# A fused transformer kernel: top-64 search among exponentials, waits moved between steps, and another order of TensorE's and ScalarE's work

## Chip, cores and metric

The kernel runs on one core of a Trainium2 chip. The metric is device time in microseconds, the median of several executions. All arithmetic is fp32.

## What is computed

Two transformer layers over 32 batches of 256 tokens with 128 channels. The first attention has 16 heads and 64 memory keys in front of the 256 keys. It mixes the heads' scores, masks them causally, keeps the 64 largest of each row, and mixes the probabilities again:

```python
dots = jnp.einsum('bhid,bhjd->bhij', q, k) * SCALE
dots = jnp.einsum('bhij,hk->bkij', dots, pre_proj)
dots = jnp.where(causal[None, None], mask_value, dots)
kth = jax.lax.top_k(dots, TOPK)[0][..., -1:]
dots = jnp.where(dots < kth, mask_value, dots)
attn = jax.nn.softmax(dots, axis=-1)
attn = jnp.einsum('bhij,hk->bkij', attn, post_proj)
out = jnp.einsum('bhij,bhjd->bhid', attn, v)
```

Each sublayer's output is added to its input and normalised. Then come a channel mix with token shift, a second attention (16 heads of 8 channels with rotary embedding, full softmax), and a mixture of 8 experts with one expert per token.

## The kernel before

**Tiling.** A batch has 256 tokens in two tiles of 128 rows. A step handles two heads of the first attention, so a batch has 8 steps (n = 0 to 7), 256 in all. Scores of a step lie in S, 128 rows of 2 x 512 columns: per head 192 columns for the first tile of rows and 320 for the second (64 memory keys and the tokens seen). There are four S buffers, one E (exponentials), one `work`, and two Pr (probabilities).

**Pipeline.** The batches overlap: in one iteration, the first attention works on its batch (flag A), the projections on the next one (P), channel mix and rotary embedding on the one before (F), the second attention on the one before that (B), routing (C), and experts (M, D) after it. The order on each engine is written out by hand in its function `step`; semaphores couple the engines. VectorE, ScalarE, GpSimd and TensorE each run all steps in that order.

**The search for the 64th largest.** Two corrections estimate a threshold with some 56 scores above it. They rest on ScalarE's counts of signs (`count`, L828, twice a step) and GpSimd's small operations (`first_correction`, L524, `second_correction`, L537). In step n:
- VectorE counts the scores above the threshold (`count_above`, L978). This writes into `work` a large negative number where a score is above and 0 elsewhere, and the row's sum into `above`.
- GpSimd adds S to `work` (`below`, L484, operation at L488), which leaves only the scores below the threshold, and computes from the count at which rank the wanted score stands among them (`rank_rows`, L490). Rows whose rank is outside 0 to 15 are flagged in `missed`.
- VectorE takes the 16 largest of `work` with MAX8 and MATCH_REPLACE8 (`upper_eight`, L989, per head, `lower_eight`, L1001), and chooses the one at the rank (`choose_kth`, L1007).
- TensorE sums the flags over the rows (a product into the bank "miss", L1627); VectorE reads that (`count_missed`, L1035). If one is set, `all_eights` (L1016) searches from scratch.
- `keep` (L1074) writes E where S is at least the 64th largest, with the row's sum, and the reciprocal follows (L1081). `flush` (L1105) then waits for all of the step's own operations and resets the counter dve_did.
- GpSimd normalises Pr one step later (`normalise`, L552), TensorE transposes it (`turn_probs`, L1418), ScalarE copies it out (`probs_out`, L786), TensorE applies it (`attend`, L1430).

**VectorE's other work** in a step: `max1_of` (L967, second attention's maxima, from PSUM), `sum_sizes` (L1055), `maxima` (L1060), batch work. At step 7 `choose_tiles` (L1162) decides which two tiles of tokens the experts take next, one after the other.

**TensorE's order in a step** (L1606): `project` (keys and values, L1405, banks pg and pu), the batch's work of this step, the wait for the second attention's exponentials and their transposition (`turn_probs1`, L1457, operation at L1462), the scores of step n + 3 (`scores`, L1397, in the same two PSUM banks as pg and pu), the miss product, the wait for ScalarE's copies of the transposed exponentials (`probs1_taken`, L1465), the second attention's next scores (`scores1`, L1387, operation at L1392, in the two banks that these copies set free), `turn_probs`, `attend1` (L1471), `attend`.

**ScalarE's order in a step** (L853): `scores_out`, `probs_out`, the first count of signs for step n + 1, the exponentials of step n (`exp_scores`, L818), those of the second attention (`exp1`, L756), the copies of keys and values (`keys_out`, `values_out`), the batch's copies, the copies of the transposed second-attention exponentials (`probs1_out`, L812), the second count of signs.

**GpSimd's order in a step** (L640): `probs_kept` (frees S and E once `keep` is done), `spread_keys` (L580, at steps 7 and 0), `below` of the first head, `first_correction`, `below` of the second, `rank_rows`, `normalise`, `mask`, `second_correction`, `first_guess`; at step 4 the indirect DMA of output rows (`write_rows`, L600), at step 6 that of the routed rows (`scatter_rows`, L620).

## Time and profile before

| | us |
|---|---|
| median of 3 runs | 4328.11 (4327.43 to 4334.99) |
| profiled execution | 4330.88 |
| its span | 4329.2 |

| engine | busy us | share |
|---|---|---|
| TensorE | 3794.3 | 88% |
| VectorE | 3687.9 | 85% |
| ScalarE | 3140.1 | 73% |
| GpSimd | 2459.3 | 57% |

The time is that of the execution, the span runs from its first to its last instruction. Busy is time in which the engine's instructions run, without waits. The profile calls TensorE's products PE, VectorE DVE, ScalarE ACT and GpSimd POOL; a letter q behind the name is that engine's queue. The steps of the first attention fill the span from about 190 to 4010 us; setup is ahead of them and a tail of experts behind them. The mean granted TensorE clock is 0.945 of full speed. The profile leaves numbers out of names, so the second attention's exponentials E1 are "E" there as well (L762, L1462).

### The profile page before, as it was taken

The page shows a single profiled execution, that of the slowest core. Times are in us where ns is not written, and L with a number is a line of the kernel's source. Part 1 is how long each engine was busy: PE and PEld are TensorE (multiplying, and loading weights), DVE is VectorE, ACT ScalarE, POOL GpSimd, SP SyncE. Part 2 cuts the span into 40 slices and gives each one's busy share as a digit, 9 for nine tenths or more (in the row PEclk, how much of TensorE's full clock was granted, in tenths as well). Part 3 has the DMA queues.
Part 4 walks back from the last instruction along what each step waited for, and adds up shares of the span by engine and source line. Part 5 has one row for each costly group of instructions (what it writes and reads, how often), then busy time and mean ns, then how long its engine had stood idle before and what let it go on. Part 6 is the DMA issues. An engine that isn't in the chain of part 4 may idle for free. (4 is left out here: it accounts for less than half of the span.)

```text
span 4329.2 us, 104248 instructions
## 1 busy us (share of the span) xinstructions
PE 3794.3 (88%) x25678; PEld 3125.4 (72%) x25678; DVE 3687.9 (85%) x13316; ACT 3140.1 (73%) x9004; POOL 2459.3 (57%) x5855
## 2 busy tenths in 40 slices
PE   7878889999999999989979999999999999988756
PEld 5466777777777777777767777777777777776645
DVE  2499999999999999999999999999999999898323
ACT  0467888888887788888768778888878888776321
POOL 0266666666666666666656666666666666566222
PEclk9899999999999999999989999999999999998865
DMA  1000000000000000000000000000000000000013
GB/s 37 4 4 4 4 6 17 17 19 19 18 19 18 19 10 16 18 19 18 19 16 19 15 11 18 18 18 19 18 19 18 19 15 10 17 18 17 28 48 90
DMA packets 53772, 82.04 MB, mean 19 GB/s; under 512 B 9308, under 2 KB 40418, under 8 KB 52996
## 3 DMA queue, kind: packets, MB, share of 16 engines
q1 hardware_dynamic: 48132, 64.79, 5.1%
q0 software_dynamic: 4864, 9.00, 0.7%
q8 instruction: 230, 3.77, 0.4%
q14 instruction: 546, 4.47, 0.4%
HBM read 64.78 MB, written 10.10 MB: 17 GB/s over the span
## 5 line engine op out<-in xcount | busy, mean ns | idle before, releaser
L488 POOL TENSOR_TENSOR work<-work,S 128x512 f32<-128x512 f32 x512 | 652.0, 1274 | 752.1 <-POOLq L527 405.5
L1462 PE MATMUL bank<-ident,E 128*128 128x128 f32 x4096 | 582.3, 302 | 225.2 <-PEq L1374 225.2
L1462 PEld LDWEIGHTS bank<-ident,E 128*128 128x128 f32 x4096 | 540.6, 213 | 258.0 <-issue 257.2
L984 DVE SCALAR_TENSOR_TENSOR work<-S,threshold,taken 128x192 f32<-128x192 f32 (+1 forms) x1024 | 579.5, 603 | 79.7 <-DVEq L982 79.6
L1427 PE MATMUL bank<-ident,Pr 128*128 128x128 f32 x4096 | 557.5, 289 | 61.5 <-PEq L1374 61.2
L1427 PEld LDWEIGHTS bank<-ident,Pr 128*128 128x128 f32 x4096 | 499.2, 197 | 154.4 <-issue 154.4
L716 ACT ACTIVATE PT<-bank 128x512 f32<-128x512 f32 x512 | 305.7, 597 | 381.5 <-ACTq L790 381.1
L558 POOL TENSOR_SCALAR Pr<-Pr,rsumA 128x192 f32<-128x192 f32 (+1 forms) x1024 | 497.1, 501 | 79.0 <-POOLq L501 77.1
L1401 PE MATMUL bank<-keys,xT 128*128 128x192 f32 (+1 forms) x2048 | 503.0, 390 | 17.2 <-PEq L1374 17.0
L835 ACT ACTIVATE signs<-S,neg_t 128x192 f32<-128x192 f32 (+1 forms) x1024 | 507.9, 508 | 4.8 <-ACTq L831 4.5
L835 ACT ACTIVATE signs<-S,fit 128x192 f32<-128x192 f32 (+1 forms) x1024 | 504.5, 496 | 3.3 <-ACTq L831 3.2
L716 ACT ACTIVATE E1T<-bank 128x512 f32<-128x512 f32 x512 | 306.7, 611 | 271.9 <-ACTq L815 271.3
L762 ACT ACTIVATE E<-bank,negmax 128x256 f32<-128x256 f32 x1024 | 398.0, 470 | 145.5 <-ACTq L759 143.2
L825 ACT ACTIVATE E<-S,neg_top 128x192 f32<-128x192 f32 (+1 forms) x1024 | 434.6, 496 | 66.9 <-ACTq L822 66.9
L1077 DVE SCALAR_TENSOR_TENSOR Pr<-S,kth,E 128x192 f32<-128x192 f32 (+1 forms) x1024 | 438.1, 484 | 9.0
L998 DVE MATCH_REPLACE8 work<-window,work 128x192 f32<-128x192 f32 (+1 forms) x1024 | 411.1, 409 | 0.0
L1401 PEld LDWEIGHTS bank<-keys,xT 128*128 128x128 f32 x2048 | 357.8, 199 | 66.4 <-issue 27.9
L994 DVE MAX8 window<-work 128x8 f32<-128x192 f32 (+1 forms) x1024 | 381.7, 414 | 22.5 <-DVEq L992 22.4
L1440 PE MATMUL acc_bank<-vals,PT 128*128 128x128 f32 x3072 | 388.3, 276 | 0.8 <-PEq L1438 0.8
L972 DVE TENSOR_REDUCE negmax<-bank 128x2 f32<-128x512 f32 x512 | 328.5, 682 | 51.9 <-DVEq L971 51.9
L1440 PEld LDWEIGHTS acc_bank<-vals,PT 128*128 128x128 f32 x3072 | 366.6, 193 | 1.6 <-issue 1.6
L1392 PE MATMUL bank<-keys,qT 32*128 32x256 f32 x2048 | 293.9, 403 | 71.8 <-PEq L1374 71.8
(226 smaller groups left out, 7997.5 us busy)
## 6 DMA issues: line engine op xcount, KB each, us to landing
wst<-experts_dram SPq DMA_DIRECT2D x70, 578.0 KB, 4.0
vals<-experts_dram SPq DMA_DIRECT2D x10, 578.0 KB, 4.4
xs<-sorted_dram SPq DMA_DIRECT2D x70, 65.0 KB, 2.4
xload<-L_attn_x_dram SPq DMA_DIRECT2D x32, 128.0 KB, 2.1
xres<-L_attn_x_dram SPq DMA_DIRECT2D x32, 128.0 KB, 2.1
out_dram<-yout,ids_i POOLq DMA_INDIRECT x80, 2.4
sorted_dram<-xrow,slot_i POOLq DMA_INDIRECT x64, 2.4
keys<-sorted_dram SPq DMA_DIRECT2D x10, 65.0 KB, 2.5
```

Source lines behind the costliest of these rows:

```text
L488: pool.tensor_tensor(work[:, h, :], work[:, h, :], S[n % AHEAD][:, h, :], ALU.add).then_inc(below_ready, 1)
L558: last = pool.tensor_scalar(probs, probs, rsumA[m % 2][:, u:u + 1], 1.0, ALU.mult, ALU.mult)
L716: return act.activation(dst, src, ACT.Copy, **kw)
L825: last = act.activation(E[:, h, c0:c1], S[n % AHEAD][:, h, c0:c1], ACT.Exp, bias=negmax[n % AHEAD][:, h, t:t + 1])
L835: last = act.activation(signs[:, h, c0:c1], S[m % AHEAD][:, h, c0:c1], ACT.Sign, bias=neg_t[:, u:u + 1], accum_out=out[:, u:u + 1])
L984: last = dve.scalar_tensor_tensor(out=work[:, h, c0:c1], in0=S[n % AHEAD][:, h, c0:c1], scalar=threshold[:, u:u + 1], in1=taken[:, 0:1].br ...
L998: dve.match_replace(work[:, h, c0:c1], window[:, u, 0:8], work[:, h, c0:c1], -BIG).then_inc(dve_did, seq.up())
L1077: dve.scalar_tensor_tensor(out=Pr[n % 2][:, PROBS[h][u % T]:PROBS[h][u % T] + c1 - c0], in0=S[n % AHEAD][:, h, c0:c1], scalar=kth[:, u:u + ...
L1401: last = pe.matmul(b[:, c0:c1], xT[:, t * P:(t + 1) * P], keys_flat[:, m, KEYS[h][t][0]:KEYS[h][t][1]], start=True, stop=True)
L1427: last = pe.matmul(b[:, j * P:(j + 1) * P], Pr[prev][:, c0:c0 + P], ident[:, :], start=True, stop=True)
L1440: last = pe.matmul(acc[:, t, :], PT[:, i, :], v, start=False, stop=last_of_batch and i in (5, 7), skip_group_check=True)
L1462: last = pe.matmul(b[:, (2 * jt + t) * P:(2 * jt + t + 1) * P], E1[:, t, h, jt * P:(jt + 1) * P], ident[:, :], start=True, stop=True)
```

## The change

- **Exponentials' search.** The count becomes `count_under`: one tensor_scalar per unit that writes 1 where a score is under the threshold and 0 elsewhere, and its sum. GpSimd's `below` multiplies that by E in place of adding S, so it waits for the exponentials too. The largest are searched among exponentials, and `keep` compares E with the 64th largest exponential. There are two E buffers; S is given back in `below`.
- **Moved waits.** VectorE uses two counters, one for even and one for odd steps, each settled in the next step after its counts. `count_missed` stands ahead of `choose_tiles`, and the bank "miss" is given back within `lower_eight`.
- **Tile choice.** `choose_tiles` takes both tiles at once from tables of twice the size.
- **GpSimd.** The second `spread_keys` moves from step 0 to step 2, `write_rows` from step 4 to 3, `scatter_rows` from step 6 to 5.
- **ScalarE.** Exponentials of step n go ahead of the first count of signs; the copy of xT to the beginning of step 5; the copies of keys and values ahead of `exp1`.
- **TensorE.** `scores` goes ahead of the wait for E1 and `turn_probs1`.

Left out of the diff are declarations, semaphores renamed, and the routing tables (for each expert two start positions, one for a first and one for a second tile).

```diff
...
         work = sb("work", P, 2, W0 + W1)
-        E = sb("E", P, 2, W0 + W1)
+        E = [sb(f"exps{i}", P, 2, W0 + W1) for i in range(2)]
         Pr = [sb(f"Pr{i}", P, 2 * (W0 + W1)) for i in range(2)]
...
-                pool.wait_ge(above_ready, 1)
-                pool.sem_inc(above_ready, -1)
-                pool.tensor_tensor(work[:, h, :], work[:, h, :], S[n % AHEAD][:, h, :], ALU.add).then_inc(below_ready, 1)
+                pool.wait_ge(E_ready, 1)
+                pool.sem_inc(E_ready, -1)
+                pool.wait_ge(under_ready, 1)
+                pool.sem_inc(under_ready, -1)
+                if h == 1:
+                    pool.sem_inc(S_free, 1)
+                pool.tensor_tensor(work[:, h, :], work[:, h, :], E[n % 2][:, h, :], ALU.mult).then_inc(below_ready, 1)
...
-                pool.tensor_scalar(rank[:, :], above[:, :], 1 / TAKEN * -1.0, float(TOPK - 1), ALU.mult, ALU.add).then_inc(pool_did, seq.up())
+                pool.tensor_tensor(rank[:, :], under[:, :], seen_less[:, :, :].rearrange("p h t -> p (h t)"), ALU.add).then_inc(pool_did, seq.up())
                 pool.wait_ge(pool_did, seq.n)
...
                 pool.sem_inc(kept_ready, -1)
-                pool.sem_inc(S_free, 1)
                 pool.sem_inc(E_free, 1)
...
                     spread_keys(0)
-                if n == 0 and "B" in on:
+                if n == 2 and "B" in on:
                     spread_keys(P // 2)
...
                     normalised(x2, x2pre, 3, x2_ready)
-                if n == 4 and "D" in on:
+                if n == 3 and "D" in on:
                     write_rows()
-                if n == 6 and "C" in on:
+                if n == 5 and "C" in on:
                     scatter_rows()
...
             act.sem_inc(S_free, AHEAD)
-            act.sem_inc(E_free, 1)
+            act.sem_inc(E_free, 2)
...
                     for t, (c0, c1) in enumerate(COLS):
-                        last = act.activation(E[:, h, c0:c1], S[n % AHEAD][:, h, c0:c1], ACT.Exp, bias=negmax[n % AHEAD][:, h, t:t + 1])
-                last.then_inc(E_ready, 1)
+                        last = act.activation(E[n % 2][:, h, c0:c1], S[n % AHEAD][:, h, c0:c1], ACT.Exp, bias=negmax[n % AHEAD][:, h, t:t + 1])
+                    last.then_inc(E_ready, 1)
...
                     scores_out(n + 2)
+                if n == 5 and "P" in on:
+                    copy(xT[:, :], xT_next[:, :]).then_inc(xT_ready, 1)
                 if live(it, n, -2):
                     probs_out()
+                if "A" in on:
+                    exp_scores(n)
                 if live(it, n, 1):
                     count(n + 1, guessed, fit[(n + 1) % 2][:, 0, :], signsum[0])
-                if "A" in on:
-                    exp_scores(n)
                 if n == 0 and "C" in on:
...
                     values1_out(0)
-                if "B" in on:
-                    exp1()
                 if ("A" if n == 0 else "P") in on:
...
                     values_out(STEPS * (turn + (n > 0)) + (n - 1) % STEPS)
+                if "B" in on:
+                    exp1()
                 outs = []
...
                     outs += [xsT_ready, bank_free[BANK["mt"]]]
-                if n == 5 and "P" in on:
-                    copy(xT[:, :], xT_next[:, :]).then_inc(xT_ready, 1)
                 if n == 5 and "F" in on:
...
-            def count_above(n, h):
+            def count_under(n, h):
...
                 for u, _, c0, c1 in units[2 * h:2 * h + 2]:
-                    last = dve.scalar_tensor_tensor(out=work[:, h, c0:c1], in0=S[n % AHEAD][:, h, c0:c1], scalar=threshold[:, u:u + 1],
-                                                    in1=taken[:, 0:1].broadcast_to([P, c1 - c0]), op0=ALU.is_ge, op1=ALU.mult,
-                                                    accum_out=above[:, u:u + 1])
-                last.then_inc(above_ready, 1)
+                    last = dve.tensor_scalar(work[:, h, c0:c1], S[n % AHEAD][:, h, c0:c1], threshold[:, u:u + 1], 0.0,
+                                             ALU.is_lt, ALU.add, accum_out=under[:, u:u + 1])
+                last.then_inc(under_ready, 1)
...
-            def lower_eight(got):
+            def lower_eight(got, counted):
...
                     dve.max(window[:, u, 8:WINDOW], work[:, h, c0:c1]).then_inc(dve_did, seq.up())
+                    if u == 0:
+                        dve.wait_ge(dve_did, counted)
+                        dve.sem_inc(bank_free[BANK["miss"]], 1)
...
                 for r in range(TOPK // 8):
-                    src = S[n % AHEAD] if r <= 1 else work
+                    src = E[n % 2] if r <= 1 else work
                     if r > 0:
...
-            def repair(n, counted):
-
-                dve.wait_ge(dve_did, counted)
-                dve.sem_inc(bank_free[BANK["miss"]], 1)
+            def repair(n):
+
                 dve.wait_ge(rank_ready, 1)
...
-                dve.wait_ge(E_ready, 1)
-                dve.sem_inc(E_ready, -1)
                 dve.wait_ge(P_free, 1)
...
                 for u, h, c0, c1 in units:
-                    dve.scalar_tensor_tensor(out=Pr[n % 2][:, PROBS[h][u % T]:PROBS[h][u % T] + c1 - c0], in0=S[n % AHEAD][:, h, c0:c1],
-                                             scalar=kth[:, u:u + 1], in1=E[:, h, c0:c1], op0=ALU.is_ge, op1=ALU.mult,
+                    dve.scalar_tensor_tensor(out=Pr[n % 2][:, PROBS[h][u % T]:PROBS[h][u % T] + c1 - c0], in0=E[n % 2][:, h, c0:c1],
+                                             scalar=kth[:, u:u + 1], in1=E[n % 2][:, h, c0:c1], op0=ALU.is_ge, op1=ALU.mult,
                                              accum_out=psumA[:, u:u + 1]).then_inc(dve_did, seq.up())
...
             def flush():
-                if seq.n:
-                    dve.wait_ge(dve_did, seq.n)
-                    dve.sem_inc(dve_did, -seq.reset())
+                for i in range(2):
+                    if seqs[i].n:
+                        dve.wait_ge(dve_dids[i], seqs[i].n)
+                        dve.sem_inc(dve_dids[i], -seqs[i].reset())
+
+            def settle(i):
+
+                if seqs[i].n:
+                    dve.wait_ge(dve_dids[i], seqs[i].n)
+                    dve.sem_inc(dve_dids[i], -seqs[i].reset())
...
+                both = backlog[:, :, :].rearrange("p i e -> p (i e)")
+                dve.tensor_tensor(backlog[:, :, :], arrived.unsqueeze(1).broadcast_to([P, 2, EXP + 1]), done, ALU.subtract).then_inc(dve_did, seq.up())
+                dve.wait_ge(dve_did, seq.n)
+                dve.max(longest[:, :], both).then_inc(dve_did, seq.up())
+                dve.wait_ge(dve_did, seq.n)
+                dve.tensor_tensor(taken_up[:, :, :], both.unsqueeze(1).broadcast_to([P, T, 2 * (EXP + 1)]),
+                                  longest[:, 0:T].unsqueeze(2).broadcast_to([P, T, 2 * (EXP + 1)]), ALU.is_equal).then_inc(dve_did, seq.up())
+                dve.wait_ge(dve_did, seq.n)
                 for q in range(T):
-                    dve.tensor_tensor(backlog[:, :], arrived, done, ALU.subtract).then_inc(dve_did, seq.up())
-                    dve.wait_ge(dve_did, seq.n)
-                    dve.tensor_reduce(longest[:, :], backlog[:, :], AX.X, ALU.max).then_inc(dve_did, seq.up())
-                    dve.wait_ge(dve_did, seq.n)
-                    dve.tensor_scalar(taken_up[:, :], backlog[:, :], longest[:, 0:1], None, ALU.is_ge).then_inc(dve_did, seq.up())
-                    dve.wait_ge(dve_did, seq.n)
-                    dve.tensor_tensor(found[:, :, :], starts, taken_up[:, :].unsqueeze(1).broadcast_to([P, 2, EXP + 1]),
+                    dve.tensor_tensor(found[:, q, :, :], starts, taken_up[:, q, :].unsqueeze(1).broadcast_to([P, 2, 2 * (EXP + 1)]),
                                       ALU.mult).then_inc(dve_did, seq.up())
-                    dve.wait_ge(dve_did, seq.n)
-                    dve.tensor_reduce(begin[:, :], found[:, :, :], AX.X, ALU.add).then_inc(dve_did, seq.up())
-                    dve.scalar_tensor_tensor(out=done[:, 0:EXP], in0=taken_up[:, 0:EXP], scalar=float(P), in1=done[:, 0:EXP],
-                                             op0=ALU.mult, op1=ALU.add).then_inc(dve_did, seq.up())
-                    dve.wait_ge(dve_did, seq.n)
-                    dve.tensor_copy(begin_i[:, i, 2 * q:2 * q + 2], begin[:, :]).then_inc(dve_did, seq.up())
-                    dve.wait_ge(dve_did, seq.n)
+                dve.tensor_reduce(tiles_of[:, :], taken_up[:, :, :].rearrange("p q (i e) -> p e (q i)", i=2), AX.X, ALU.add).then_inc(dve_did, seq.up())
+                dve.wait_ge(dve_did, seq.n)
+                dve.tensor_reduce(begin[:, :, :], found[:, :, :, :], AX.X, ALU.add).then_inc(dve_did, seq.up())
+                dve.scalar_tensor_tensor(out=done[:, :, 0:EXP], in0=tiles_of[:, 0:EXP].unsqueeze(1).broadcast_to([P, 2, EXP]), scalar=float(P),
+                                         in1=done[:, :, 0:EXP], op0=ALU.mult, op1=ALU.add).then_inc(dve_did, seq.up())
+                dve.wait_ge(dve_did, seq.n)
+                dve.tensor_copy(begin_i[:, i, :], begin[:, :, :].rearrange("p q k -> p (q k)")).then_inc(dve_did, seq.up())
+                dve.wait_ge(dve_did, seq.n)
                 dve.sem_inc(begin_ready, 1)
...
             def step(it, n, on, turn):
+                nonlocal seq, dve_did
+                seq, dve_did = seqs[n % 2], dve_dids[n % 2]
                 last_batch = isinstance(it, int) and it == nb + 2
...
                 if "A" in on:
-                    count_above(n, 0)
+                    count_under(n, 0)
                 if "B" in on:
...
                 if "A" in on:
-                    count_above(n, 1)
+                    count_under(n, 1)
+                settle((n + 1) % 2)
                 if live(it, n, 1):
...
                     turned_part(qT, slice(P // 2, P), 0).then_inc(kT_ready, 1)
+                if "A" in on:
+                    count_missed()
+                    counted = seq.n
                 if n == STEPS - 1 and "C" in on and not last_batch:
...
                 if "A" in on:
-                    count_missed()
-                    counted = seq.n
-                    lower_eight(got)
-                    repair(n, counted)
+                    lower_eight(got, counted)
+                    repair(n)
                     probs_wanted()
...
                     keep(n)
-                flush()
...
             iterations(dve, iteration)
+            flush()
             pad_rows()
...
                 batch_work(n, on)
-                if "B" in on:
-                    pe.wait_ge(E1_ready, 1)
-                    pe.sem_inc(E1_ready, -1)
-                    give_bank("s1_1")
-                    turn_probs1()
                 if live(it, n, 3):
...
                         scores((n + 3) % STEPS, h)
+                if "B" in on:
+                    pe.wait_ge(E1_ready, 1)
+                    pe.sem_inc(E1_ready, -1)
+                    give_bank("s1_1")
+                    turn_probs1()
                 if "A" in on:
...
```

## Rows read from the trace of the kernel before

**Rows 1.** The page's busy line: busy us, share, instructions.

```profile
PE 3794.3 (88%) x25678; PEld 3125.4 (72%) x25678; DVE 3687.9 (85%) x13316; ACT 3140.1 (73%) x9004; POOL 2459.3 (57%) x5855
```

**Rows 2.** Groups by line and form, VectorE: busy us, mean ns, idle before.

```profile
L984 DVE SCALAR_TENSOR_TENSOR work<-S,threshold,taken 128x320 f32<-128x320 f32 x512 | 362.8, 709 | 0.0
...
L1077 DVE SCALAR_TENSOR_TENSOR Pr<-S,kth,E 128x320 f32<-128x320 f32 x512 | 281.6, 550 | 0.0
L984 DVE SCALAR_TENSOR_TENSOR work<-S,threshold,taken 128x192 f32<-128x192 f32 x512 | 254.4, 497 | 79.7 <-DVEq L982 79.6
...
L1077 DVE SCALAR_TENSOR_TENSOR Pr<-S,kth,E 128x192 f32<-128x192 f32 x512 | 213.9, 418 | 9.0
```

**Rows 3.** Timeline, VectorE, start of a step 0: start us, duration us, instruction, idle before.

```profile
2440.59 0.42 DVE L984 SCALAR_TENSOR_TENSOR work<-S,threshold,taken 128x192 f32<-128x192 f32 x1 [0.26 <-DVEq L982]
...
2440.93 2.23 DVE L984 SCALAR_TENSOR_TENSOR work<-S,threshold,taken 128x320 f32<-128x320 f32 x1
```

**Rows 4.** Timeline, GpSimd, the same stretch.

```profile
2440.92 1.90 POOL L587 TENSOR_TENSOR keys<-kT,routing 64x1024 f32<-64x1024 f32 x1
```

**Rows 5.** Timeline, VectorE, choosing tiles in step 7.

```profile
2432.72 0.39 DVE L1165 TENSOR_TENSOR backlog<-routing 128x9 f32<-128x9 f32 x1
...
2435.55 0.23 DVE L1178 CAST begin_i<-begin 128x2 int32<-128x2 f32 x1
2436.03 0.15 DVE L1038 TENSOR_REDUCE missed_n<-bank 1x1 int32<-1x4 f32 x1 [0.26 <-DVEq L1037]
```

**Rows 6.** TensorE's steps 6 and 0 as stretches; sum over a batch's eight.

```profile
core 0: us, PE busy (x) PEld busy (x) DVE busy (x) ACT busy (x) POOL busy (x), PEclk, DMA share, GB/s
...
2409.67:2425.99 16.32, 14.90 (x95) 12.34 (x93) 15.89 (x50) 11.27 (x33) 12.17 (x26) 0.90 0.03 10
...
2440.32:2457.85 17.53, 15.86 (x108) 13.67 (x107) 16.27 (x56) 12.59 (x36) 9.58 (x23) 0.90 0.04 10
sum 119.50, PE 110.61 PEld 92.42 DVE 112.27 ACT 96.72 POOL 75.47; mean PE 13.83 PEld 11.55 DVE 14.03 ACT 12.09 POOL 9.43
```

**Rows 7.** Waits, TensorE, 2336 to 2456 us: us in total, times, longest.

```profile
PE bank L1462 <- PEq L1374: 5.4, 4, 1.6
PE bank L1392 <- PEq L1374: 1.8, 3, 0.7
PE bank L1427 <- PEq L1374: 0.8, 2, 0.4
PE bank L1627 <- PEq L1374: 0.7, 1, 0.7
```

**Rows 8.** Timeline, TensorE, a step 2.

```profile
2353.82 0.61 PE L1409 MATMUL bank<-xT_next,A_all 128*128 128x128 f32 x4
...
2357.10 2.02 PE L1462 MATMUL bank<-ident,E 128*128 128x128 f32 x16 [0.94 <-PEq L1374]
2358.96 1.89 PE L1401 MATMUL bank<-keys,xT 128*128 128x192 f32 x8
2360.79 0.19 PE L1627 MATMUL bank<-missed,ones 128*1 128x4 f32 x2
2360.91 1.13 PE L1392 MATMUL bank<-keys,qT 32*128 32x256 f32 x8
```

**Rows 9.** Timeline, ScalarE, the same step.

```profile
2350.64 0.45 ACT L835 ACTIVATE signs<-S,fit 128x192 f32<-128x192 f32 x1
...
2352.94 1.71 ACT L825 ACTIVATE E<-S,neg_top 128x192 f32<-128x192 f32 x4 [0.23 <-ACTq L822]
2355.09 1.57 ACT L762 ACTIVATE E<-bank,negmax 128x256 f32<-128x256 f32 x4 [0.45 <-ACTq L759]
2356.53 0.61 ACT L716 ACTIVATE keys<-bank 128x512 f32<-128x512 f32 x1
...
2359.25 0.60 ACT L716 ACTIVATE E1T<-bank 128x512 f32<-128x512 f32 x1 [0.30 <-ACTq L815]
```

**Rows 10.** Timeline, GpSimd, the same step.

```profile
2353.95 1.27 POOL L488 TENSOR_TENSOR work<-work,S 128x512 f32<-128x512 f32 x1 [1.56 <-POOLq L527]
```

**Rows 11.** Timeline, TensorE, in the tail of the run.

```profile
4153.28 1.95 PE L1462 MATMUL bank<-ident,E 128*128 128x128 f32 x16
4156.25 1.06 PE L1477 MATMUL pv_bank<-E1T,vals 128*32 128x256 f32 x8 [1.01 <-PEq L1468]
```

**Rows 12.** Timeline, ScalarE, the same stretch.

```profile
4155.36 0.60 ACT L716 ACTIVATE E1T<-bank 128x512 f32<-128x512 f32 x1 [0.16 <-ACTq L815]
```

62 lines of the change are left out of this document (33 added, 29 removed).

## Prediction

> **What bounds the kernel now.** I read the page's busy shares first, then VectorE's timeline, then TensorE's waits. VectorE is busy 85% and TensorE 88% of the span [rows 1], so both have to be followed. The 256 steps (32 batches of 8) repeat closely: one batch, from 2338.35 to 2457.85 us, takes 119.5 us [rows 6]. In it VectorE never waits long. It pauses 0.26 us ahead of every step's first count, and its other losses are counts that last 2.23 us where 0.55 is usual [rows 3]. TensorE does wait: 5.4 us a batch for the second attention's exponentials (the wait ahead of L1462), and 3.3 us in three smaller groups [rows 7]. So VectorE sets the pace, with TensorE not far behind. I worked the sum against the profiled execution, 4330.88 us around a span of 4329.2; the median of the runs is 2.8 us lower, which I take off at the end.
>
> **VectorE: what it loses.** (1) The count at L984 reads two SBUF tensors. Its mean is 709 ns (320 columns) and 497 (192), against 550 and 418 for the operation of the same kind and shape at L1077 [rows 2]: 512 x 0.159 + 512 x 0.079 = 122 us over the run. The long ones coincide with GpSimd's tensor operations: 2.23 us from 2440.93, beside a 1.90 us GpSimd product from 2440.92 [rows 3, 4]. The new count has one tensor input and a constant. I take it to cost what L1077's clean form costs and not to be held. No row shows this form with an accumulator: below, it could save half the columns' time, about 0.1 to 0.17 us each; above, it keeps the 122 us. (2) The pause of 0.26 us follows the wait for the step's last operation (flush) [rows 3]. Two counters let the next step start behind it; with the usual 0.04 us of overlap that is 0.3 x 256 = 77 us. The settling wait that is added is on operations one step old, with a count queued behind it: nothing. (3) Choosing tiles takes 2432.72 to 2435.78, 3.06 us [rows 5], in 14 operations. The new form has 9, at the same 0.2 us from start to start about 1.85: 1.2 x 31 = 37 us. Altogether 236 us, or in the batch above 119.5 to about 112 us if VectorE stayed the bound.
>
> The Trainium skill ("VectorE: DVE Perf Modes", the perf-mode tier table) lets fp32 tensor_scalar between SBUF tensors run two elements a cycle, and says that such a mode holds GpSimd's port too ("SBUF — State Buffer", Who interferes with whom). That page excepts the form that writes its accumulator. By the first rule alone the counts would get shorter and the 122 us of holding would stay; by the exception they keep their length and the holding goes. No run here shows it, and my sum follows L1077's row.
>
> **Exponentials and GpSimd.** GpSimd's product in `below` now needs the exponentials, where the sum at L488 needed only the scores. ScalarE used to run four sign counts from 2350.64 and then four exponentials from 2352.94 to 2354.65, after the sum at 2353.95 had begun [rows 9, 10]. With exponentials first they start near 2350.6 and end near 2352.3. That covers it in most steps; the wait for a free buffer (0.23 us here) goes with the second one. The sign counts end some 1.7 us later, and GpSimd's first correction with them, but the second half's product starts only behind the count of that half, so I give this nothing. If the cover were gone, each us of delay beyond about 2 us would stop VectorE at its first maxima, with everything behind them. The two spread_keys, output-row and scatter moves shift GpSimd work of 2 to 4 us between steps. GpSimd is busy 57% [rows 1]: nothing, and at the worst 1 us in two steps of a batch. The DMA issues move with them on GpSimd's queue; they land an iteration before their readers.
>
> **TensorE and ScalarE: the new order.** Here I see a cost. Before: project, batch work, turn E1 (16 products, 1.86 us to the next start), scores (1.83 us), miss, then the second attention's scores at L1392 [rows 8]. ScalarE copies the turned E1 out while TensorE does the scores: its second copy runs from 2359.25 to 2359.85 [rows 9], and L1392 starts at 2360.91 with no wait. After: scores, turn E1, miss, L1392. L1392 needs both banks back from ScalarE, and only the miss product (0.12 us) lies between. The end of the run shows this turn-round uncovered: TensorE stands 1.01 us between the last turning product and the first product that needs the copies [rows 11], of which the copy takes 0.60 us [rows 12]. L1392 takes two banks more (about 0.2 us) and has the miss as cover (0.12): 1.05 us a step, 8.4 us a batch. Bounds: 0.3 us (copy half covered) and 1.2.
>
> What it gets for that: the wait for E1 is filled by the scores. TensorE starts the turn 0.44 us after ScalarE's last exponential ends (2356.66 to 2357.10) [rows 8, 9]. In the new order ScalarE's key and value copies (0.48 us from start to start) come first. Counted from the step's first product (2353.82), values can be copied near +1.9, E1 is done near +4.0 and TensorE could start turning at +4.45. Its own queue reaches that point at +3.6 plus the batch work of the step. Only the steps with under 0.9 us of batch work wait: 0.45, 0.7 and 0.2 us, 1.35 a batch.
>
> TensorE's batch then: 119.5 less the waits of 8.7 [rows 7], less what the lower clock costs. Two of the eight steps ran at a mean clock of 0.90, 16.32 and 17.53 us long [rows 6], so they lost about a tenth of each, 3.4 us. That leaves 107.4 us of work at full clock. Add 8.4 and 1.35: 117.2. I take the slow stretch of the last of these steps as gone, since the 1.57 us wait there goes, and keep the other (1.6): 118.8 us a batch. This is above VectorE's 112, so **TensorE becomes the bound** and most of the 236 us turns into waits of VectorE for the miss product. That wait stands ahead of choosing tiles now, so that at step 7 nothing covers it any more.
>
> **The sum.** 119.5 - 118.8 = 0.7 us for each of the 27 full batches: 19 us. In the first five batches the second attention is missing or TensorE has less to do, and VectorE's own saving shows, about 3 us each: 15. The tail gets shorter tile choices, mostly beside other work: 5. 4331 - 39 = 4292, less 2.8 for the median: about **4288**.
>
> **Rivals.**
> A, VectorE stays the bound. If the turn-round is covered (its lower bound 0.3 us a step gives TensorE 111 to 113 us a batch), the 236 us show: 4331 - 236 = 4095. At step 7 the miss product may cost back 0.6 to 1.5 us a batch, so 4095 to 4140. For it: TensorE's 8.7 us of waits a batch follow VectorE. Against it: the 1.01 us of rows 11.
> B, the saving and the turn-round cancel, and both slow stretches stay: 117.2 + 3.4 = 120.6 in place of 119.5 in the 27 batches, plus 30, less the 20 of start and tail: 4338, around no change.
> C, slower: each step now has a hole of 1 us in TensorE, and the clock falls more often for it. The deciding point is a clock loss of more than 3 us a batch, above the 117.2. With two more slow stretches (3.4 us) than now: 117.2 + 6.8 = 124.0, 4.5 x 27 = 122 more, less 20: 4430. For it: the lower clock followed steps with waits. Against: after the wait of 0.94 us before L1462 the turning products took their usual 2.02 us [rows 8].
> D, the count is still held by GpSimd (the 122 us stay on VectorE). VectorE then needs about 116 us a batch and TensorE stays the bound: near the forecast.
>
> **Chances.** My forecast, a TensorE bound between 116.5 and 120 us a batch (4235 to 4325), 0.50, D in it; A 0.22; B 0.13; C 0.15. The range of eight in ten reaches into A and C: 4105 to 4370. A measurement of this kernel can tell about 0.2% (8.7 us) from no change: faster by more 0.64, within it 0.14, slower by more 0.22.
>
> **What would show it.** Right: a wait of 0.9 to 1.2 us ahead of L1392's product in nearly every step, near none ahead of the E1 transposes, VectorE waiting 1 to 3 us for the miss product at steps 3 and 7, and counts of 0.42 and 0.55 us without long ones. Wrong: no wait ahead of L1392's product and a batch of 112 us (A); the granted clock lower in more than two steps of a batch (C); VectorE waiting at its first maxima for GpSimd, which would mean that the exponentials come too late.

## The result, and the profile after

The changed kernel takes **4494.25 us** (median of 4 runs, 4485.22 to 4510.93), the kernel before 4331.55 in the runs beside it. The ratio is 1.0379, with a 95% interval of 1.0345 to 1.0413: slower by 163 us, where I had forecast 40 us faster. The time also lies outside my range of 4105 to 4370.

The busy line of the page, to be read beside [rows 1]:

```profile
PE 3917.4 (87%) x25678; PEld 3262.1 (73%) x25678; DVE 3546.3 (79%) x13116; ACT 3154.2 (70%) x9004; POOL 2509.2 (56%) x5856
```

VectorE does 142 us less work, as it should. TensorE runs the same 25678 products and is busy for 123 us longer. The same products took longer, so look at the clock: its mean is 0.915, against 0.945 before.

The waits of TensorE over the whole run (us in total, times, longest us):

```profile
PE bank L1411 <- PEq L1393: 271.2, 256, 1.5
PE bank L1646 <- PEq L1393: 90.7, 130, 2.1
PE bank L1481 <- PEq L1393: 41.9, 76, 2.6
PE bank L1446 <- PEq L1393: 27.3, 22, 2.2
```

L1411 is the second attention's scores (L1392 before). They wait in every one of the 256 steps, 1.06 us each in the mean. I call this wait the hole. L1646 is the miss product (L1627 before); it now waits too. L1481 is the E1 transposes (L1462 before), whose wait is mostly gone. The same view of before:

```profile
PE bank L1462 <- PEq L1374: 225.2, 168, 3.2
PE bank L1392 <- PEq L1374: 71.8, 95, 1.6
PE bank L1427 <- PEq L1374: 61.2, 72, 2.4
...
PE bank L1627 <- PEq L1374: 22.5, 31, 3.2
```

So 381 us in these four places became 431, 50 us more; other waits shrank a little, and over the whole span TensorE's idle time grew by 37 us (534.9 to 571.8). With the 123 us of longer products that is the 160 us by which the span grew. The longer products are the larger part. The groups of TensorE by line and form from 1900 to 3500 us, with the mean ns of one product, first of before, then of after:

```profile
L1462 PE MATMUL bank<-ident,E 128*128 128x128 f32 x1680 | 237.8, 301 | 88.8 <-PEq L1374 88.8
L1427 PE MATMUL bank<-ident,Pr 128*128 128x128 f32 x1680 | 222.4, 283 | 17.2 <-PEq L1374 17.2
...
L1477 PE MATMUL pv_bank<-E1T,vals 128*32 128x256 f32 x840 | 111.0, 385 | 0.0
```

```profile
L1446 PE MATMUL bank<-ident,Pr 128*128 128x128 f32 x1616 | 264.1, 331 | 0.4 <-PEq L1393 0.2
L1481 PE MATMUL bank<-ident,E 128*128 128x128 f32 x1622 | 199.9, 276 | 9.8 <-PEq L1393 9.8
...
L1496 PE MATMUL pv_bank<-E1T,vals 128*32 128x256 f32 x808 | 120.4, 424 | 0.0
L1411 PE MATMUL bank<-keys,qT 32*128 32x256 f32 x808 | 115.0, 398 | 105.4 <-PEq L1393 105.4
...
L1646 PE MATMUL bank<-missed,ones 128*1 128x4 f32 x202 | 19.4, 166 | 28.8 <-PEq L1393 28.8
```

The transposes of Pr went from 283 to 331 ns and the products of attend1 from 385 to 424. These are the two groups that come right behind L1411. The E1 transposes, which before stood behind the longest wait, went the other way, from 301 to 276. The scores of the first attention, ahead of the hole, take 432 ns (320 columns) against 437. One step shows why. Its timeline on TensorE, from the last two of the 16 E1 transposes on, and the same stretch in slices of 1 us (columns: slice, length, TensorE busy and its products, granted clock, DMA share, GB/s):

```profile
2409.82 0.39 PE L1481 MATMUL bank<-ident,E 128*128 128x128 f32 x2
2410.81 0.19 PE L1646 MATMUL bank<-missed,ones 128*1 128x4 f32 x2 [0.60 <-PEq L1393]
2411.86 1.13 PE L1411 MATMUL bank<-keys,qT 32*128 32x256 f32 x8 [0.86 <-PEq L1393]
2412.92 3.04 PE L1446 MATMUL bank<-ident,Pr 128*128 128x128 f32 x16
2415.89 1.68 PE L1496 MATMUL pv_bank<-E1T,vals 128*32 128x256 f32 x8
```

```profile
2410.00:2411.00 1.00, 0.40 (x4) 1.00 0.00 0
2411.00:2412.00 1.00, 0.14 (x2) 1.00 0.00 0
2412.00:2413.00 1.00, 1.00 (x9) 1.00 0.00 0
2413.00:2414.00 1.00, 1.00 (x8) 0.89 0.00 0
2414.00:2415.00 1.00, 1.00 (x7) 0.50 0.03 8
2415.00:2416.00 1.00, 1.00 (x7) 0.50 0.02 8
2416.00:2417.00 1.00, 1.00 (x6) 0.50 0.00 0
2417.00:2418.00 1.00, 1.00 (x8) 0.90 0.00 0
```

TensorE stood for 0.60 and 0.86 us. In the slice from 2413 the clock falls, stays at 0.50 (1.2 GHz) for the next three, and rises again. The 16 records of the transposes take 3.04 us in place of 2.0. Not every step pays: the three steps behind this one ran at 1.00, though the first two had a hole of 1.20 us and the third three waits of 0.47, 0.60 and 0.71. In slices of 1 us from 1900 to 3500 us, 46 such slow stretches follow the holes of 101 steps, where before there were 18 in 105 steps, three of them twice as long (one slow stretch behind a wait of about 20 us, which every kernel has here, is left out of both).

The hole itself is the turn-round of [rows 11]. TensorE and ScalarE in another step:

```profile
2440.98 1.95 PE L1481 MATMUL bank<-ident,E 128*128 128x128 f32 x16
2442.16 0.60 ACT L722 ACTIVATE E1T<-bank 128x512 f32<-128x512 f32 x1 [3.56 <-ACTq L821]
2442.86 0.19 PE L1646 MATMUL bank<-missed,ones 128*1 128x4 f32 x2
2443.05 0.60 ACT L722 ACTIVATE E1T<-bank 128x512 f32<-128x512 f32 x1 [0.30 <-ACTq L821]
...
2444.25 1.13 PE L1411 MATMUL bank<-keys,qT 32*128 32x256 f32 x8 [1.20 <-PEq L1393]
```

Between the last E1 transpose (end at 2442.93) and the scores (2444.25) TensorE has nothing but the miss product. It waits for ScalarE's second copy, which ends at 2443.65. ScalarE was not late with other work: it had stood 3.56 us ahead of the first copy.

VectorE, groups over the whole run, against [rows 2]:

```profile
L991 DVE TENSOR_SCALAR_CACHE_REDUCE work<-S,threshold 128x320 f32<-128x320 f32 x512 | 277.8, 543 | 0.1
...
L991 DVE TENSOR_SCALAR_CACHE_REDUCE work<-S,threshold 128x192 f32<-128x192 f32 x512 | 209.0, 408 | 53.8 <-DVEq L989 53.8
...
L1000 DVE MAX8 window<-work 128x8 f32<-128x192 f32 x512 | 182.3, 356 | 133.2 <-DVEq L998 132.3
```

The counts (L991) are no longer stretched beside GpSimd: 543 and 408 ns in the mean, and none of the 1024 takes over 564. The first maxima (L1000) wait 132 us for GpSimd's product; the old order and b_new_order below tell what that means.

### The profile page after: what moved, and what is told of

Read it like the earlier page. It is cut to its first block and busy times, and to the rows that moved or that the text cites. A ratio compares the mean times of both kernels' runs of the same rounds, so it can differ in the third digit from the quotient of the medians.

```text
span 4489.2 us, 104305 instructions
## 1 busy us (share of the span) xinstructions
PE 3917.4 (87%) x25678; PEld 3262.1 (73%) x25678; DVE 3546.3 (79%) x13116; ACT 3154.2 (70%) x9004; POOL 2509.2 (56%) x5856
## 5 line engine op out<-in xcount | busy, mean ns | idle before, releaser
L495 POOL TENSOR_TENSOR work<-work,exps 128x512 f32<-128x512 f32 x512 | 653.3, 1276 | 594.5 <-POOLq L492 547.5
L1446 PE MATMUL bank<-ident,Pr 128*128 128x128 f32 x4096 | 700.7, 341 | 27.5 <-PEq L1393 27.3
L1446 PEld LDWEIGHTS bank<-ident,Pr 128*128 128x128 f32 x4096 | 639.9, 246 | 111.1 <-issue 111.1
L1481 PEld LDWEIGHTS bank<-ident,E 128*128 128x128 f32 x4096 | 499.7, 195 | 107.1 <-issue 84.6
L1481 PE MATMUL bank<-ident,E 128*128 128x128 f32 x4096 | 518.0, 281 | 42.0 <-PEq L1393 41.9
L1411 PE MATMUL bank<-keys,qT 32*128 32x256 f32 x2048 | 296.3, 403 | 271.2 <-PEq L1393 271.2
L1420 PE MATMUL bank<-keys,xT 128*128 128x192 f32 (+1 forms) x2048 | 496.6, 385 | 13.2 <-PEq L1393 11.6
L991 DVE TENSOR_SCALAR_CACHE_REDUCE work<-S,threshold 128x192 f32<-128x192 f32 (+1 forms) x1024 | 448.4, 475 | 53.9 <-DVEq L989 53.8
L1000 DVE MAX8 window<-work 128x8 f32<-128x192 f32 (+1 forms) x1024 | 383.8, 416 | 133.3 <-DVEq L998 132.3
L1082 DVE SCALAR_TENSOR_TENSOR Pr<-exps,kth 128x192 f32<-128x192 f32 (+1 forms) x1024 | 440.0, 485 | 9.0
L831 ACT ACTIVATE exps<-S,neg_top 128x192 f32<-128x192 f32 (+1 forms) x1024 | 433.5, 497 | 2.0 <-ACTq L828 2.0
L1411 PEld LDWEIGHTS bank<-keys,qT 32*128 32x128 f32 x2048 | 197.4, 187 | 293.8 <-issue 293.2
L1420 PEld LDWEIGHTS bank<-keys,xT 128*128 128x128 f32 x2048 | 343.9, 191 | 68.0 <-issue 26.1
```

Of the source, the lines that this page charges most:

```text
L495: pool.tensor_tensor(work[:, h, :], work[:, h, :], E[n % 2][:, h, :], ALU.mult).then_inc(below_ready, 1)
L831: last = act.activation(E[n % 2][:, h, c0:c1], S[n % AHEAD][:, h, c0:c1], ACT.Exp, bias=negmax[n % AHEAD][:, h, t:t + 1])
L991: last = dve.tensor_scalar(work[:, h, c0:c1], S[n % AHEAD][:, h, c0:c1], threshold[:, u:u + 1], 0.0, ALU.is_lt, ALU.add, accum_out=under[: ...
L1082: dve.scalar_tensor_tensor(out=Pr[n % 2][:, PROBS[h][u % T]:PROBS[h][u % T] + c1 - c0], in0=E[n % 2][:, h, c0:c1], scalar=kth[:, u:u + 1], ...
L1411: last = pe.matmul(b[i][:, t * TOK:(t + 1) * TOK], qT[rows, t * P:(t + 1) * P], keys1[rows, n % 4, :], start=True, stop=True)
L1420: last = pe.matmul(b[:, c0:c1], xT[:, t * P:(t + 1) * P], keys_flat[:, m, KEYS[h][t][0]:KEYS[h][t][1]], start=True, stop=True)
```

## The experiments

All ratios are against the kernel before on the same chip, whose median was between 4329 and 4335 us. Kernels built from the changed one keep its line numbers, or are shifted by one or two.

### Putting the order back, and the order alone

**a_old_order** is the change with the old order of two blocks on TensorE and of two on ScalarE.

```diff
+                if "B" in on:
+                    exp1()
                 if ("A" if n == 0 else "P") in on:
                     keys_out((n - 1) % STEPS)
                     values_out(STEPS * (turn + (n > 0)) + (n - 1) % STEPS)
-                if "B" in on:
-                    exp1()
...
+                if "B" in on:
+                    pe.wait_ge(E1_ready, 1)
+                    pe.sem_inc(E1_ready, -1)
+                    give_bank("s1_1")
+                    turn_probs1()
                 if live(it, n, 3):
...
                     for h in range(2):
                         scores((n + 3) % STEPS, h)
-                if "B" in on:
-                    pe.wait_ge(E1_ready, 1)
-                    pe.sem_inc(E1_ready, -1)
-                    give_bank("s1_1")
-                    turn_probs1()
```

> The changed kernel with TensorE's turn of E1 again ahead of the scores, and ScalarE's second-attention exponentials again ahead of the copies of keys and values; all else stays changed. Theory 1 (the new order costs: a hole of 1.2 us between the turn of E1 and the second attention's next scores, 271 us over the run, and a lower clock for it): the hole goes, VectorE is the bound with its savings, 4095 to 4160 us, granted clock near 0.945 or above. Rival (the search among exponentials costs: GpSimd's product and correction wait for ScalarE, and VectorE for them): still 4440 us or more, with VectorE's waits ahead of its first maxima near 130 us.

Measured: 4230.96 us, ratio 0.977 (0.9747 to 0.9793). The order costs 263 us, and the rest of the change saves 98, well short of the 236 that I had priced. The time lies between my two ranges: the hole was the loss, as theory 1 says, but the savings are smaller than I took them for.

**b_new_order** is the kernel before with the new order of these blocks and the earlier copy of xT, and nothing else: the diff above read the other way round, and

```diff
                 if live(it, n, 2):
                     scores_out(n + 2)
+                if n == 5 and "P" in on:
+                    copy(xT[:, :], xT_next[:, :]).then_inc(xT_ready, 1)
```

> The kernel before with only the order changed: scores ahead of the turn of E1 on TensorE; copies of keys and values ahead of the second attention's exponentials and the copy of xT at the start of step 5 on ScalarE. Theory 1: slower than before by about as much as the change, 4450 to 4550 us, a wait of about 1.2 us ahead of the second attention's scores in each step, clock near 0.915. Rival: near 4331 us, 4300 to 4350, since TensorE has slack behind VectorE.

Measured: 4486.36 us, ratio 1.0365 (1.0344 to 1.0387), clock 0.923. Its wait ahead of the second attention's scores, from 1900 to 3500 us:

```profile
PE bank L1392 <- PEq L1374: 97.3, 100, 1.4
```

The order by itself costs 157 us in the old kernel: the loss comes without the exponentials' search. VectorE's wait at its first maxima comes without it too. In the same stretch it is 6.7 us before, 38.2 in the changed kernel and 36.7 here. I had named this wait as the sign that the exponentials come too late. It appeared, and by itself it does not mean that.

### One engine's order at a time

**a_pe_old** has the second part of a_old_order's diff alone (TensorE), **a_act_old** the first part alone (ScalarE).

> The changed kernel with TensorE's order alone put back (wait for E1 and its transposes ahead of scores); ScalarE still copies keys and values ahead of E1's exponentials. Theory 1, TensorE's order carries the whole cost: near a_old_order, 4225 to 4300; what is above 4231 is the exponentials' delay of 0.48 us in the steps where TensorE waits for them (44 of about 109 in the middle of a_old_order), up to 0.4 x 0.48 x 256 = 50 us. Rival, the two orders share the cost: 4330 to 4400.

> The changed kernel with ScalarE's order alone put back (E1's exponentials ahead of the copies of keys and values). TensorE's scores need the banks that these copies free, so they may wait for them. Theory 1 (TensorE's order carries the cost): 4490 to 4560, with waits ahead of scores in place of those ahead of E1's transposes. Rival, ScalarE's order carries it: 4230 to 4350.

| TensorE's order | ScalarE's order | us | ratio (95% interval) |
|---|---|---|---|
| old | old (a_old_order) | 4231 | 0.977 (0.9747 to 0.9793) |
| old | new (a_pe_old) | 4362 | 1.0082 (1.0065 to 1.0099) |
| new | old (a_act_old) | 4551 | 1.0501 (1.0484 to 1.0519) |
| new | new (after) | 4494 | 1.0379 (1.0345 to 1.0413) |

TensorE's order carries most, but for a_pe_old the rival held: the two share the cost, with 131 us for ScalarE's order. The reason stands in its TensorE waits from 1900 to 3500 us:

```profile
PE bank L1481 <- PEq L1393: 120.8, 92, 2.4
```

In a_old_order it was less than half:

```profile
PE bank L1481 <- PEq L1393: 53.1, 44, 1.5
```

I had counted the later exponentials only where TensorE already waited; it now waits for them in 92 steps of 105, and 131 us are 0.51 a step. With TensorE's new order the sign turns: with E1's exponentials ahead of the copies, the scores (L1420) have to wait for their banks, and the new ScalarE order is 57 us better. The wait in a_act_old from 1900 to 3500 us; the change has 0.7 us there:

```profile
PE bank L1420 <- PEq L1393: 24.7, 28, 1.5
```
The two orders have to be judged together; TensorE's is the one that costs on either line (320 and 132 us).

### Filling the hole with work that is there

**a_fill** moves the transposes of Pr ahead of the scores of the second attention.

```diff
+                if live(it, n, -1):
+                    turn_probs((n - 1) % 2)
                 if "B" in on:
                     probs1_taken()
...
                     scores1((n + 1) % STEPS)
-                if live(it, n, -1):
-                    turn_probs((n - 1) % 2)
```

> The changed kernel with one more move: TensorE turns the first attention's probabilities (2 us) between the miss product and the second attention's next scores, where the hole is. Theory 1: the hole of 1.2 us goes, 8 x 1.2 = 9.6 us a batch, and the clock rises, 4494 - 260 - up to 100: 4130 to 4250 us. Rival: the wait moves ahead of the turned probabilities, as they come from GpSimd: 4440 to 4500 us.

Measured: 4403.85 us, ratio 1.018 (1.0156 to 1.0205). It gives back 90 us of the 263 and lies between my two ranges. L1411 no longer waits, but the transposes do, for their own banks: ahead of L1446 stand 99.1 us in 126 waits from 1900 to 3500 us, in place of 0.2. By the code, the transposes need banks 4 and 5, and the miss product, which now stands directly ahead, has taken bank 5 until VectorE has read it; bank 4 can still be held by a copy of ScalarE. No run tells these two apart. The cover had a wait of its own.

### Filling it with idle products: the price of the clock

**a_busy_hole** keeps the hole, but TensorE multiplies the identity by itself 8 times in it. Results are not used.

```diff
+                if "B" in on:
+                    hole = take_bank("pt_0")
+                    for _ in range(8):
+                        pe.matmul(hole[:, 0:P], ident[:, :], ident[:, :], start=True, stop=True)
+                    give_bank("pt_0")
                 if "B" in on:
                     probs1_taken()
```

> The changed kernel with 8 unused products (identity by identity, 128 columns, about 0.9 us) in the hole, ahead of the second attention's next scores. They give no useful result and shorten no chain. Theory 1 with the clock as a part of the cost: granted clock back to 0.94 or above, 100 to 150 us less, 4345 to 4400 us. If the hole costs by its length alone: clock 0.915 still, 4494 us or up to 40 more.

Measured: 4515.24 us, ratio 1.0431 (1.0411 to 1.0451), with the clock up from 0.915 to 0.969. At first sight that acquits the clock. But the products in the hole took far more than the hole, as the group of that kernel from 1900 to 3500 us shows (100 steps):

```profile
L1650 PE MATMUL bank<-ident 128*128 128x128 f32 x1600 | 203.0, 280 | 8.1 <-PEq L1393 8.0
```

That is 2.03 us a step in a hole of 1.06. The run gained by the clock and lost it again by length. It matches neither of my two cases and tells nothing apart. The same kernel with 4 and with 2 products does:

> The changed kernel with 4 products of the identity in the hole ahead of the second attention's scores, in place of the 8 of a_busy_hole. The 8 took 2.03 us a step (203.0 us in 100 steps), about twice the hole of 1.06 us that they filled, so that run could not tell a cost of the clock from one of length. Four should take 1.0 us, what the hole takes anyway. Theory 1, the hole costs twice, once as idle time and once by a lower clock on the products behind it (TensorE's busy time per step is 14.2 us in the changed kernel, 13.3 with the hole filled): the idle part stays, the clock part goes, 4494 less 0.75 us x 256 is about 4300, between 4250 and 4340. Theory 2, a loop between TensorE and ScalarE sets the step whatever the clock: 4480 to 4530.

> As a_hole4 with 2 products, 0.5 us in a hole of 1.06: they cannot lengthen the step. Theory 1 (clock): the remaining wait of about 0.55 us per step lets the clock fall in some steps only, 4300 to 4420. Theory 2 (loop): no gain, 4480 to 4510.

Measured: **a_hole4** 4329.72 us, ratio 0.9997 (0.9987 to 1.0006), clock 0.969; **a_hole2** 4379.15 us, ratio 1.0112 (1.0081 to 1.0144), clock 0.955. Four idle products a step make the changed kernel 165 us faster. Its groups from 1900 to 3500 us (105 steps):

```profile
L1446 PE MATMUL bank<-ident,Pr 128*128 128x128 f32 x1680 | 215.4, 281 | 0.0
...
L1650 PE MATMUL bank<-ident 128*128 128x128 f32 x840 | 119.3, 285 | 8.6 <-PEq L1393 8.3
...
L1496 PE MATMUL pv_bank<-E1T,vals 128*32 128x256 f32 x840 | 111.0, 385 | 0.0
```

The transposes are back at 281 ns and attend1 at 385. The hole is as long as before (1.14 us a step of filling), so what came back is the clock's part. Slow stretches are gone too: one in 105 steps, where the changed kernel has 46 in 101.

A table of the mean step in that stretch, worked out from the windows view (busy), the waits and the number of miss products. The one wait of about 20 us that each of these kernels has there, ahead of project, is taken out. The step count is good to one in a hundred.

| kernel | steps | step us | TensorE work | filling | TensorE idle | VectorE busy |
|---|---|---|---|---|---|---|
| before | 105 | 15.03 | 13.77 | | 1.26 | 14.22 |
| after | 101 | 15.64 | 14.21 | | 1.44 | 13.79 |
| a_hole2 | 103 | 15.34 | 13.65 | 0.69 | 1.00 | 13.73 |
| a_hole4 | 105 | 15.05 | 13.36 | 1.14 | 0.55 | 13.63 |
| a_busy_hole | 100 | 15.80 | 13.32 | 2.03 | 0.46 | 13.78 |
| a_old_order | 108 | 14.62 | 13.73 | | 0.89 | 13.75 |

Read it downwards. The work is the same in every row; what differs is the clock. At nearly full clock (0.99 in this stretch) it takes 13.35 us, in the changed kernel 14.21 (clock 0.94). So the clock costs 0.85 us a step or 6.8 a batch, and the hole 1.04 us a step. The slow stretches give nearly the same: each loses 1.7 us of full clock, and 46 of them are 0.77 us a step. TensorE sets the pace in the new order, so both reach the time. In a_hole4 0.59 of the 0.85 show as a shorter step: the filling is 0.10 us longer than the hole was, and the other waits grow by 0.15.

### What the old order is bound by

Filling the hole does not explain why a_old_order saves 98 us in place of 236. Four kernels ask why. Each is a_old_order with one edit more; the first takes work from TensorE, the other three put one part of the change back.

**o_less_pe** leaves out two of eight transposing products in turn_probs1.

```diff
-                        for t in range(T):
+                        for t in range(T - jt):
                             last = pe.matmul(b[:, (2 * jt + t) * P:(2 * jt + t + 1) * P], E1[:, t, h, jt * P:(jt + 1) * P], ident[:, :], start=True, stop=True)
```

> a_old_order (4231) with 2 of the 8 transposing products of the second attention's exponentials left out (second tile of rows, second half of keys, both heads), so their part of E1T is stale. That takes 0.5 us of TensorE's 2.0 us for them out of each step and nothing from any other engine. Theory 1, TensorE sets the time in the old order, work and turn-rounds together: most of 0.5 x 256 = 128 us goes, 4100 to 4140. Rival, VectorE sets it (busy 13.6 of 14.7 us a step): 4210 to 4231. In between, 4140 to 4200, both set steps in turn.

Measured: 4230.22 us, ratio 0.9758 (0.9738 to 0.9777). Nothing is gained: TensorE does not set the time in the old order. Waits of VectorE in that kernel from 1900 to 3500 us, and then those of a_old_order:

```profile
DVE window L1000 <- DVEq L998: 23.9, 52, 1.2
DVE work L991 <- DVEq L989: 21.8, 109, 0.8
DVE missed_n L1047 <- DVEq L1046: 18.7, 31, 1.2
```

```profile
DVE work L991 <- DVEq L989: 21.9, 109, 0.8
DVE window L1000 <- DVEq L998: 21.4, 54, 1.1
DVE missed_n L1047 <- DVEq L1046: 19.8, 31, 1.6
```

They are nearly the same, while TensorE's idle time grew from 0.89 to 1.19 us a step. Of the half microsecond only 0.29 show as less busy time (13.44 in place of 13.73), at a clock of 0.97 in place of 0.98. VectorE, with 13.75 us of work in 14.62, is the busiest engine, and I take its sequence as what sets the pace in the old order. No run takes work from VectorE there, so this is read from its busy time and not shown.

**o_flush** waits at the end of each step again.

```diff
                     keep(n)
+                flush()
```

> a_old_order (4231) with VectorE's counters flushed at the end of each step again, so that VectorE pauses 0.26 to 0.3 us ahead of every step's first count. It asks how much of a saving on VectorE reaches the time once the order is the old one. Theory 1, VectorE has slack (it waits at three places, 63 us of 1600) and TensorE sets most steps, so the 77 us that this pause was priced at show by a third or less: 4231 to 4257. Rival, VectorE sets the pace and the prediction's price was right: 4300 to 4310.

Measured: 4245.5 us, ratio 0.9799 (0.978 to 0.9817), 14 us above a_old_order, hardly clear of the noise, as the two intervals overlap. The pause costs little, though VectorE has hardly any slack. Its waits from 1900 to 3500 us:

```profile
DVE work L991 <- DVEq L989: 33.3, 109, 0.9
DVE window L1000 <- DVEq L998: 16.9, 51, 1.1
DVE missed_n L1047 <- DVEq L1046: 15.0, 25, 1.5
```

The pause ahead of the first count is 0.31 us with the flush and 0.20 without: most of the pause stands there in any case. The flush owned 0.11 us of it, 28 us of a run. Of these, some come out of the two waits behind it, 4.5 and 4.8 us shorter here.

**o_signs** puts the first count of signs ahead of the exponentials again, **o_pool** GpSimd's spread_keys, write_rows and scatter_rows back into steps 0, 4 and 6.

```diff
-                if "A" in on:
-                    exp_scores(n)
                 if live(it, n, 1):
                     count(n + 1, guessed, fit[(n + 1) % 2][:, 0, :], signsum[0])
+                if "A" in on:
+                    exp_scores(n)
```

```diff
-                if n == 2 and "B" in on:
+                if n == 0 and "B" in on:
                     spread_keys(P // 2)
...
-                if n == 3 and "D" in on:
+                if n == 4 and "D" in on:
                     write_rows()
-                if n == 5 and "C" in on:
+                if n == 6 and "C" in on:
                     scatter_rows()
```

> a_old_order with ScalarE's first count of signs ahead of the exponentials of the step again. The prediction gave this order nothing. Now the product in GpSimd's below needs the exponentials, so with the signs first they end about 1.7 us later, while GpSimd's first correction gets its sums earlier and its waits for them (25.0 us for L535 in 1600 us) and VectorE's at its first maxima (21.4) may go. Theory 1, exponentials first is needed: 4260 to 4330, with longer waits at VectorE's first maxima L1000. Rival, the signs are the urgent ones: 4190 to 4225.

> a_old_order with GpSimd's three moved pieces put back (second spread_keys at step 0, write_rows at step 4, scatter_rows at step 6). The prediction gave the moves nothing, at the worst 1 us in two steps of a batch. Theory 1: 4222 to 4240, no difference beyond 0.2%. Rival, they were worth it: 4250 to 4290, with VectorE waiting longer at L1000 in steps 0 and 6.

Measured: o_signs 4255.84 us, ratio 0.9827 (0.9803 to 0.985), with the wait at L1000 up from 21.4 to 24.8 us and that ahead of L1411 from 24.7 to 28.8; o_pool 4229.01 us, ratio 0.9754 (0.9734 to 0.9774). The exponentials' place is worth about 25 us, just under the range that I expected; the GpSimd moves are worth nothing.

### An order with both covers

**o_split** computes one head's scores ahead of the E1 transposes and the other's behind them. **o_split_k** and **o_split_kv** are the same with ScalarE's copy of the keys, or of keys and values, ahead of exp1.

```diff
                 if live(it, n, 3):
                     if n == 5:
                         pe.wait_ge(xT_ready, 1)
                         pe.sem_inc(xT_ready, -1)
+                    scores((n + 3) % STEPS, 0)
...
                     turn_probs1()
-                    for h in range(2):
-                        scores((n + 3) % STEPS, h)
+                if live(it, n, 3):
+                    scores((n + 3) % STEPS, 1)
```

> A version meant to have both covers: a_old_order with the scores of the step's first head ahead of the wait for E1 and its transposes, those of the second head behind them. One head's scores take about 0.9 us. Theory 1 (TensorE's idle time and what its clock loses by it set the time): the first head fills most of the wait for E1 (53.1 us in 1600, 1.2 us in 44 steps), the second still covers the 1.06 us turn-round but for about 0.1 us; the time falls by 50 to 110 us: 4120 to 4180. Rival, E1 itself depends on what TensorE feeds to ScalarE, and the wait comes back elsewhere or the half-covered turn-round costs more: 4230 to 4330.

> o_split (4231) with ScalarE copying the keys ahead of E1's exponentials and the values behind them, so that the bank of the first head's scores is free when TensorE comes to them; the exponentials come 0.24 us later. In o_split TensorE waited 47.8 us of 1600 ahead of scores (46 times) and 52.9 ahead of the second attention's scores. Theory 1, the wait at the first head's scores was for that bank: it goes, 4150 to 4210. Rival, it was for the second head's bank (values), or the wait for E1 comes in its place: 4225 to 4290.

> o_split with both copies ahead of E1's exponentials, the change's order on ScalarE (0.48 us later). With TensorE's old order that cost 131 us (a_pe_old), with its new one it saved 57 (a_act_old against the change). Theory 1, the split needs both banks early: 4130 to 4200. Rival, the exponentials' delay shows as a wait for E1: 4235 to 4300.

Measured: o_split 4230.98 us, ratio 0.9774 (0.9745 to 0.9803); o_split_k 4257.54 us, ratio 0.9824 (0.9808 to 0.9841); **o_split_kv 4214.09 us, ratio 0.9723 (0.9698 to 0.9748)**, the fastest of all. TensorE's waits from 1900 to 3500 us, o_split first:

```profile
PE bank L1411 <- PEq L1393: 52.9, 109, 1.1
PE bank L1420 <- PEq L1393: 47.8, 46, 1.5
```

```profile
PE bank L1411 <- PEq L1393: 53.4, 109, 1.1
PE bank L1481 <- PEq L1393: 43.7, 41, 1.5
```

In o_split the wait for E1 was replaced by one for the scores' banks. With both copies early that goes, and part of the wait for E1 returns. The turn-round keeps 0.49 us a step where I had expected 0.1: one head's scores cover half of it, not all. The clock is nearly full (0.99 here), so that half hole costs little more than its length: TensorE's work takes 13.52 us a step in o_split_kv. If VectorE sets the pace in these orders, as above, that is why the better cover gives no more than 17 us; I had expected 50 or more for o_split. Its rival held, and for o_split_kv neither range did. Why o_split_k is slower than both of its neighbours stays open.

## Why the prediction was wrong

**What bounds it, and the cost of the hole: right.** I priced the uncovered turn-round at 1.05 us a step; it is 1.06 (271.2 / 256). The wait for E1 was to be 1.35 us a batch and is 0.8 in the steady part (9.8 us in 101 steps). VectorE's waits for the miss product reach 2.2 us, within the 1 to 3 that I had named. TensorE's work at full clock was to be 107.4 us a batch; a_hole4 shows 8 x 13.36 = 106.9. TensorE did become the bound.

**The step that failed** is the one where I took one slow stretch as gone and kept the other, 1.6 us of clock loss a batch. The runs show 6.8 us (0.85 a step, a_hole4 against after). That is 5.2 us a batch or about 140 us over 27 batches. I had let a hole of over 1 us in every step stand without a price of its own, although [rows 6] showed two slow steps in a batch with fewer waits, and took the one stretch behind a wait that ran at full clock as evidence. This was rival C, to which I gave 0.15. Its 6.8 us of clock is what came, and so is its sign, the clock lower in more than two steps of a batch (46 in 101 steps, 3.6 a batch). Its time of 4430 is still 64 us too low: its batch of 124.0 us is 1.1 short of the measured one, 30 us over 27 batches, and the rest must lie outside them, where I had counted 20 us of savings. The last subtraction of my sum has a slip of 1 us (4292 less 2.8 is 4289); nothing hangs on it.

**What I did not see** is the wait of the miss product: 0.29 us a step or 2.3 a batch, 90.7 us over the run against 22.5. By the code it shares bank 5 with the batch's work, and in four steps of eight ScalarE gives that bank back only behind the copies of E1T. With the scores moved ahead, TensorE comes to it directly behind the transposes that those copies wait for. The trace fits, with this wait in 51 of 101 steps; no run frees the bank earlier, so the reason is read and not shown. The sum of a batch with the measured terms: 106.9 + 8.3 + 0.8 + 2.3 + 6.8 = 125.1, where I had 118.8 and the trace has 8 x 15.64 = 125.1. The 0.8 in it is the wait for E1. That it closes proves little, as the 6.8 is itself the difference between 8 x 14.21 and 106.9.

**VectorE's savings: one right, one too large, and a wait too little.** The counts fell by 617.2 - 486.8 = 130 us, where I had 122. The new form is as long as the two-tensor form and is not held. Of the two rules of the Trainium skill that I weighed ("VectorE: DVE Perf Modes" and "SBUF — State Buffer", Who interferes with whom), the exception for the form with an accumulator is the one that the trace agrees with: 543 ns for 320 columns, beside 550 for the two-tensor form, is no double rate, and no count takes over 564. Choosing tiles takes 1.64 us (2534.32 to 2535.96) in place of 3.06, I had 1.85. The flush was priced at 77 us and is worth about 14: I took the whole pause of [rows 3] as the flush's, but with the flush gone 0.20 us of it stay. I gave the exponentials' place nothing. VectorE's wait at its first maxima was 6.7 us in this stretch before and is 21.4 in a_old_order, so the product in `below` does come later; without the new place of the exponentials it would cost 25 us more. GpSimd's moves cost nothing, as said.

**Rival A** asked what happens if the turn-round is covered. That is a_old_order: TensorE is not the bound there, and VectorE most likely is, as A says, but at 4231 and not at 4095. 151 us of VectorE's work are gone, and about 53 came back as time in which it isn't busy. The waits at the first maxima are 34 us of these (0.13 us a step); the rest I can't assign. Rival B was wrong in size, D in its premise.

## What to carry to other kernels

On TensorE a hole has two prices, its length and the slower clock behind it, and the second can come near the first (here 1.04 and 0.85 us a step); read the mean duration of the products behind a wait, not only the wait. Before a block is moved, ask what it covered: these scores hid a copy that two engines pass to and fro, and every step paid for its move. A filler of idle products no longer than the hole is a cheap test that separates the two prices; one that is longer misleads, so read its own duration before its verdict.

## What was unexpected of the hardware

Waits of 0.60 and 0.86 us within 2 us, between stretches of full work, were followed by a stretch at a clock of 0.50. The waits of a step do not settle it: from 1900 to 3500 us a slow stretch follows in 27 of the 51 steps with a wait at the miss product too and in 19 of the 50 without, and the same pattern of waits ran at full clock in one batch and not in another. What decides stays open. The Trainium skill ("TensorE: Matmul & The Clock Gate", What's actually happening) says that the clock has a full and a half level and that activity decides between them; the trace agrees, with 1.00 and 0.50 and nothing else except in slices that hold a change. And two idle products, which left half of the hole open (a_hole2), brought back 115 us, 70% of what the full filling did; 15 slow stretches were left in 103 steps.
